# Moving the shift of four normalisations from VectorE to GpSimd, with new orders of work on every engine

## The diff under test

For each of the four normalisations, VectorE's one instruction for the shift goes, and GpSimd makes a negated mean and then the product, two small instructions. The shift is no longer in VectorE's list. Loads of x for the groups 3 to 10 are no longer issued ahead of the loop: they stand in the slots of SyncE's list, as later ones did before. Some weight loads change places, and three (q, k, v) move behind the first transpose. The lists of all engines and the use of the PSUM banks are new; with them many pieces change to an earlier part (the exponentials of the heads from part 5 to 4, the scores from 4 to 3, the features of the last layer from 7 to 6), and semaphores go from one piece to a neighbouring one.

```diff
+            def negate_mean0(g):
+                pool.wait_ge(mean_var0_done, g + 1)
+                pool.tensor_scalar(nmean0[g % 2][:, :], moments0[g % 2][:, :, 0], -1.0, 0.0, ALU.mult, ALU.add)
+
+            def shift0(g):
+                pool.wait_ge(power0_done, g + 1)
+                pool.tensor_tensor(nshift0[g % 2][:, :], nmean0[g % 2][:, :], rstd0[g % 2][:, :], ALU.mult).then_inc(shift0_done, 1)
-            def shift0(g):
-                dve.wait_ge(power0_done, g + 1)
-                dve.scalar_tensor_tensor(nshift0[g % 2][:, :], moments0[g % 2][:, :, 0], -1.0, rstd0[g % 2][:, :], ALU.mult, ALU.mult).then_inc(shift0_done, 1)
...
             def load_x(g):
-                if g < XBUF:
+                if g < FIRST_LOADS:
                     return
...
             def move0(g):
...
+                if g == 0:
+                    sp.dma_start(w_f[:, :, COL_WQ:COL_WQ + D], rows(w_q)).then_inc(w_loaded["q"], 16)
+                    sp.dma_start(w_f[:, :, COL_WK:COL_WK + D], rows(w_k)).then_inc(w_loaded["k"], 16)
+                    sp.dma_start(w_f[:, :, COL_WV:COL_WV + D], rows(w_v)).then_inc(w_loaded["v"], 16)
+                    for k in range(2, FIRST_LOADS):
+                        load(k).then_inc(x_moved[k % XBUF], 16)
```

More of the change, by code:

```diff
@@ L36 @@
 COLS = COL_WO + D
+FIRST_LOADS = 3
 W_LOADS = {"3": 48, "o": 32, "j": 16, "i": 16, "q": 16, "k": 16, "v": 16}
@@ L92, in build @@
         moments0 = pair("moments0", [P, GROUP, 2], F32)
-        vareps0, rstd0, nshift0 = (pair(n, [P, GROUP], F32) for n in ("vareps0", "rstd0", "nshift0"))
+        vareps0, rstd0, nmean0, nshift0 = (pair(n, [P, GROUP], F32) for n in ("vareps0", "rstd0", "nmean0", "nshift0"))
         relu0 = pair("relu0", [P, GROUP, D], F32)
@@ L96, in build @@
         moments1 = pair("moments1", [P, GROUP, 2], F32)
-        vareps1, rstd1, nshift1 = (pair(n, [P, GROUP], F32) for n in ("vareps1", "rstd1", "nshift1"))
+        vareps1, rstd1, nmean1, nshift1 = (pair(n, [P, GROUP], F32) for n in ("vareps1", "rstd1", "nmean1", "nshift1"))
         relu1 = pair("relu1", [P, GROUP, D], F32)
@@ L100, in build @@
         moments2 = pair("moments2", [P, GROUP, 2], F32)
-        vareps2, rstd2, nshift2 = (pair(n, [P, GROUP], F32) for n in ("vareps2", "rstd2", "nshift2"))
+        vareps2, rstd2, nmean2, nshift2 = (pair(n, [P, GROUP], F32) for n in ("vareps2", "rstd2", "nmean2", "nshift2"))
         relu2 = pair("relu2", [P, GROUP, D], F32)
@@ L104, in build @@
         moments3 = pair("moments3", [P, GROUP, 2], F32)
-        vareps3, rstd3, nshift3 = (pair(n, [P, GROUP], F32) for n in ("vareps3", "rstd3", "nshift3"))
+        vareps3, rstd3, nmean3, nshift3 = (pair(n, [P, GROUP], F32) for n in ("vareps3", "rstd3", "nmean3", "nshift3"))
         relu3 = pair("relu3", [P, GROUP, D], F32)
@@ L148, in build @@
         ps = [ctx.enter_context(nc.psum_tensor(f"ps{k}", [P, BANK], F32)) for k in range(BANKS)]
-        f0_ps = ps[5]
-        r0_ps = ps[4]
+        f0_ps = ps[2]
+        r0_ps = ps[7]
         p0_ps = ps[3]
[L152 to L157, removed]
-        v_ps = ps[6]
[L159 to L170, removed]
+        s0_ps = ps[3]
+        ag0_ps = ps[4]
+        ag1_ps = ps[0]
+        m1_ps = ps[4]
+        q_ps = ps[0]
+        k_ps = ps[1]
+        v_ps = ps[6]
+        sc0_ps = ps[1]
+        sc1_ps = ps[5]
+        sc2_ps = ps[2]
+        sc3_ps = ps[7]
+        sh0_ps = ps[6]
+        sh1_ps = ps[0]
+        pr_ps = ps[3]
+        f30_ps = ps[4]
+        f31_ps = ps[5]
+        r3_ps = ps[6]
+        p3_ps = ps[3]
+        s3_ps = ps[3]
         sc_ps = [sc0_ps, sc1_ps, sc2_ps, sc3_ps]
@@ L208, in build @@
         update0_1_done = sem("update0_1_done")
-        stats1_0_done = sem("stats1_0_done")
+        add_feat0_done = sem("add_feat0_done")
+        stats1_1_done = sem("stats1_1_done")
         mean_var1_done = sem("mean_var1_done")
@@ L213, in build @@
         shift1_done = sem("shift1_done")
-        norm1_1_done = sem("norm1_1_done")
+        norm1_0_done = sem("norm1_0_done")
         relu_hi1_done = sem("relu_hi1_done")
@@ L222, in build @@
         keep_agg_1_done = sem("keep_agg_1_done")
+        split_agg_1_done = sem("split_agg_1_done")
         message_1_done = sem("message_1_done")
@@ L230, in build @@
         shift2_done = sem("shift2_done")
-        norm2_0_done = sem("norm2_0_done")
+        norm2_1_done = sem("norm2_1_done")
+        add_out_bias_done = sem("add_out_bias_done")
         rows_hi2_done = sem("rows_hi2_done")
@@ L274, in build @@
         update2_1_done = sem("update2_1_done")
-        stats3_1_done = sem("stats3_1_done")
+        stats3_0_done = sem("stats3_0_done")
         mean_var3_done = sem("mean_var3_done")
@@ L279, in build @@
         shift3_done = sem("shift3_done")
-        norm3_1_done = sem("norm3_1_done")
+        norm3_0_done = sem("norm3_0_done")
         rows_hi3_done = sem("rows_hi3_done")
@@ L287, in build @@
         logit_rows3_done = sem("logit_rows3_done")
-        leaky3_1_done = sem("leaky3_1_done")
+        leaky3_0_done = sem("leaky3_0_done")
         row_max3_done = sem("row_max3_done")
@@ L320, in _ @@
             sp.dma_start(bqk[:, :], b_qk).then_inc(bias_loaded, 16)
+            sp.dma_start(w_f[:, :, COL_WO:COL_WO + D], rows(w_o)).then_inc(w_loaded["o"], 16)
+            sp.dma_start(bv_col[:, :], b_v).then_inc(w_loaded["o"], 16)
+            sp.dma_start(w_f[:, :, COL_W3:COL_W3 + D], rows(w3)).then_inc(w_loaded["3"], 16)
+            sp.dma_start(w3t_f[:, :, :], rows(w3_t)).then_inc(w_loaded["3"], 16)
+            sp.dma_start(a3_f[:, :, :], rows(a3)).then_inc(w_loaded["3"], 16)
             sp.dma_start(b1_row[:, :], b1.partition_broadcast(P)).then_inc(bias_loaded, 16)
             sp.dma_start(bo_row[:, :], b_o.partition_broadcast(P)).then_inc(bias_loaded, 16)
[L323 to L327, removed]
+            load(1).then_inc(x_moved[1 % XBUF], 16)
             sp.dma_start(w_f[:, :, COL_WJ:COL_WJ + D], rows(w_j)).then_inc(w_loaded["j"], 16)
             sp.dma_start(w_f[:, :, COL_WI:COL_WI + D], rows(w_i)).then_inc(w_loaded["i"], 16)
[L330 to L335, removed]
             def load_x(g):
-                if g < XBUF:
+                if g < FIRST_LOADS:
                     return
@@ L377, in slot @@
                 at(3, move2)
-                at(0, move0)
                 at(5, move_out)
                 at(6, move3)
+                at(0, move0)
                 at(7, store_x)
@@ L441, in feat0 @@
                 pe.wait_ge(move0_done[g % 2], 16 * (g // 2) + 16)
+                if g >= 4:
+                    pe.wait_ge(split_head_2_done, g - 3)
                 for b in range(GROUP):
@@ L518, in make_key @@
                     pe.wait_ge(w_split, W_TURN.index("k") + 1)
-                if g < graph_groups - 1:
-                    pe.wait_ge(update1_1_done, g + 2)
+                if g >= 1:
+                    pe.wait_ge(split_head_0_done, g)
                 for e in range(KC):
@@ L533, in make_value @@
                 if g >= 1:
-                    pe.wait_ge(update2_1_done, g)
+                    pe.wait_ge(split_out_0_done, g)
                 for b in range(GROUP):
@@ L562, in head_sum_0 @@
             def head_sum_0(g):
+                if g >= 2:
+                    pe.wait_ge(leaky3_0_done, g - 1)
                 for h in range(HEADS):
@@ L572, in head_sum_1 @@
                 pe.wait_ge(move_heads_lo_done[g % 2], 16 * (g // 2) + 16)
-                pe.wait_ge(split_value_done, g + 1)
+                if g < graph_groups - 3:
+                    pe.wait_ge(split_agg_1_done, g + 4)
                 for h in range(HEADS):
@@ L613, in feat3_1 @@
                 if g < graph_groups - 2:
-                    pe.wait_ge(split_head_0_done, g + 3)
+                    pe.wait_ge(split_head_1_done, g + 3)
                 for c in range(KC):
@@ L621, in logit_rows3 @@
                 pe.wait_ge(keep_feat3_1_done, g + 1)
+                if g < graph_groups - 2:
+                    pe.wait_ge(split_value_done, g + 3)
                 logit_rows(r3_ps, g3[g % 2], 257).then_inc(logit_rows3_done, 1)
@@ L640, in slot @@
             def slot(at):
[L641 to L649, removed]
+                at(5, head_sum_0)
+                at(1, gat_sum0)
                 at(2, message_0)
-                at(1, gat_sum0)
-                at(5, head_sum_1)
-                at(5, head_sum_0)
                 at(7, turn_probs3_0)
@@ L657, in slot @@
                 at(7, gat_sum3)
+                at(4, make_value)
                 at(3, make_query)
+                at(5, project_0)
+                at(5, project_1)
                 at(3, make_key)
                 at(0, feat0)
-                at(5, project_0)
-                at(5, project_1)
                 at(6, feat3_0)
+                at(6, feat3_1)
+                at(0, logit_rows0)
+                at(1, aggregate_1)
+                at(6, logit_rows3)
+                at(1, aggregate_0)
```

(148 more changed lines are left out.)

130 lines of the change are left out of this document (43 added, 87 removed).

## The computation

```
h = relu(layernorm(x)); x = x + gat0(h)            # one-head graph attention, softmax over neighbours
h = relu(layernorm(x)); x = x + messages(h)        # deg*(h Wi + b) + A (h Wj)
h = relu(layernorm(x)); x = x + attention(h)       # 8 heads, masked softmax, output projection
h = relu(layernorm(x)); x = x + gat3(h)            # graph attention, 256 features
layernorm(x) = (x - mean) / sqrt(var + 1e-5)
```

## The kernel as it stood

| | |
|---|---|
| median of three runs | 1240.56 us (1239.69 to 1240.86) |
| the profiled execution: its own time / its span | 1239.11 us / 1237.3 us |
| TensorE matmul busy | 1114.0 us (90%) |
| VectorE busy | 1135.2 us (92%) |
| ScalarE busy | 1107.4 us (90%) |
| GpSimd busy | 828.1 us (67%) |
| the chain that ended last | VectorE 51%, ScalarE 31%, TensorE 7%, DMA 5%, issue 4% |

### Profiler output for the unedited kernel

How to read it: one execution, slowest core, us unless ns; L and a number is a source line. 1 busy time by engine, 2 the same in 40 slices (tenths; PEclk the granted TensorE clock), 3 DMA queues, 4 the chain that set the end, 5 groups by cost and what they waited for, 6 DMA issues and landing times.

```text
span 1237.3 us, 39816 instructions
## 1 busy us (share of the span) xinstructions
PE 1114.0 (90%) x15256; PEld 921.2 (74%) x15256; DVE 1135.2 (92%) x3549; ACT 1107.4 (90%) x3337; POOL 828.1 (67%) x966
## 2 busy tenths in 40 slices
PE   3688999999999999999999999999999999999875
PEld 2466787777778777877877777777787778778753
DVE  3599999999999999999999999999999999999962
ACT  2489999999999999999999999999999999999862
POOL 2577777767777776767677677767777776777511
PEclk9899999999999999999999999999999999999986
DMA  6135787776787678777767777887787688867752
GB/s 197 35 78 121 138 136 138 156 159 131 149 158 151 130 159 159 140 137 163 152 129 159 154 142 138 160 155 136 148 155 145 140 154 152 143 144 154 140 120 52
DMA packets 575934, 173.33 MB, mean 140 GB/s; under 512 B 539648, under 2 KB 575744, under 8 KB 575744
## 3 DMA queue, kind: packets, MB, share of 16 engines
q1 hardware_dynamic: 574976, 170.46, 70.2%
q10 hardware_dynamic: 768, 0.33, 0.1%
HBM read 19.73 MB, written 16.78 MB: 30 GB/s over the span
## 4 chain that ended last, share of the span: by engine, by line
DVE 51%; ACT 31%; PE 7%; DMA 5%; issue 4%; SPq 1%; POOL 1%; POOLq 0%; DVEq 0%
ACT ps L1116 5%; ACT ps L1128 5%; DVE head_nmax L856 3%; ACT relu L1035 3%; DVE agg_lo L803 3%; DVE agg_lo L809 3%; DVE query_lo L844 3%; DMA mix_t<-mix_rows 3%; ACT relu L1155 2%; DVE head_lo L870 2%; DVE key_lo L848 2%; DVE head_lo L882 2%; DVE head_lo L878 2%; DVE head_lo L874 2%; ACT relu L1158 2%
## 5 line engine op out<-in xcount | busy, mean ns | idle before, releaser
L397 PE MATMUL ps<-w_hi,h_t 128*128 128x256 f16 (+2 forms) x768 | 189.1, 258 | 13.0 <-DMA h_t<-h_rows 12.7
L398 PE MATMUL ps<-w_lo,h_t 128*128 128x256 f16 (+2 forms) x768 | 188.5, 257 | 0.0
L399 PE MATMUL ps<-w_hi,h_t 128*128 128x256 f16 (+2 forms) x768 | 188.4, 257 | 0.0
L1254 POOL TENSOR_TENSOR rstd<-vareps,minus_half 128x2 f32<-128x2 f32 x64 | 44.9, 702 | 148.0 <-DVE vareps L795 148.0
L397 PE MATMUL ps<-w_hi,agg_hi 128*128 128x256 f16 x512 | 140.5, 274 | 0.0
L398 PE MATMUL ps<-w_lo,agg_hi 128*128 128x256 f16 x512 | 140.1, 274 | 0.0
L399 PE MATMUL ps<-w_hi,agg_lo 128*128 128x256 f16 x512 | 140.0, 273 | 0.0
L399 PE MATMUL ps<-h_t,w_lo 128*128 128x256 f16 x512 | 139.9, 273 | 0.0
L397 PE MATMUL ps<-h_t,w_hi 128*128 128x256 f16 x512 | 139.9, 273 | 0.0
L398 PE MATMUL ps<-h_t,w_hi 128*128 128x256 f16 x512 | 139.8, 273 | 0.0
L1288 POOL TENSOR_TENSOR rstd<-vareps,minus_half 128x2 f32<-128x2 f32 x64 | 44.9, 701 | 121.4 <-DVE vareps L932 121.4
(11 more groups left out here) (187 smaller groups left out, 5086.9 us busy)
## 6 DMA issues: line engine op xcount, KB each, us to landing
x<-in_x SPq DMA_DIRECT2D x64, 256.0 KB, 3.2
out<-x SPq DMA_DIRECT2D x64, 256.0 KB, 2.3
h_t<-h_rows SPq DMA_TRANSPOSE x192, 3.0
head_t_hi<-head_hi SPq DMA_TRANSPOSE x64, 4.7
head_t_lo<-head_lo SPq DMA_TRANSPOSE x64, 4.1
mix_t<-mix_rows SPq DMA_TRANSPOSE x64, 3.3
w_f<-in_w_o SPq DMA_DIRECT2D x1, 256.0 KB, 4.5
w3t_f<-in_w_t SPq DMA_DIRECT2D x1, 256.0 KB, 4.3
```

Source lines behind the costliest of these rows:

```text
L397: pe.matmul(o, lh, rh, start=start, stop=False)
L398: pe.matmul(o, lh, rl, start=False, stop=False)
L399: return pe.matmul(o, ll, rh, start=False, stop=stop)
L1254: pool.tensor_tensor(rstd1[g % 2][:, :], vareps1[g % 2][:, :], minus_half[:, :], ALU.pow).then_inc(power1_done, 1)
```

## Measured

The kernel after takes 1192.46 us, the median of four runs (1184.8 to 1194.74), against 1240.7 us before in the same comparison.

What follows compares the result with a forecast made beforehand. It took three nearly full engines, VectorE first, to hold the steady stretch, with ScalarE and TensorE remaining after the change. 1240.6 less 23 us (steady slots) and 3 us (filling) gave about 1214 us, range 1194 to 1237 us.

Steps and rivals of the forecast that it cites:

- the hop of the result: Shift's way to ScalarE: it loses a hop from GpSimd to VectorE; no size given.
- VectorE is held first, and the change takes it off: Steady stretch: VectorE, busy 154.7 of 160 us, is fullest; without the shifts it is no longer the tightest engine.
- The shifts hold VectorE for 1.38 us a slot: Steady slot: four shifts hold VectorE 483 + 416 + 337 + 148 ns, all of it taken off.
- VectorE at 142 of 160 us: Steady stretch: 9 slots give back 12.4 us, leaving VectorE at about 142 of 160 us.
- ScalarE's work unchanged, and half of its idle time, 0.4 us a slot, 23 us: Steady slots: ScalarE's 152.8 us of work stays; losing half its 7.2 us idle per 160 us saves about 23 us.
- The half: Steady slots: half of the about 46 us limit counted, since ScalarE takes turns with VectorE and TensorE.
- The prediction's slot of 17.8 us: Steady stretch before: each shift occurs 36 times in 640 us, so a slot takes about 17.8 us.
- 3 us from the filling: Filling: fewer loads of x stand ahead of the first transposes, counted as 3 us.
- nothing from the end: End of the kernel: the sum, 1240.6 - 23 - 3, has no term for it.
- GpSimd's price: GpSimd per slot: eight added instructions at 0.2 us each add 1.6 us to 12.9 us busy, which fits.
- The rival in which each costs as much as the power's 0.70 us: GpSimd then needs 18.5 us a slot, time about 1275 us; chance of slower by over 0.2%: 0.13.

## Afterwards

### Why the prediction was right in kind and too small

**The main cause: the shift stood still on VectorE behind GpSimd's instructions, and VectorE was the fullest engine.** Each engine works through a fixed list of pieces, and one round of it is a slot, in which one more group of two graphs is begun. With the shift alone moved to GpSimd, in the old lists, the kernel took 1197.25 us, ratio 0.9649 (0.9629 to 0.9668): 43 of the 48 us. With VectorE making the same four shifts again, into tiles that nobody reads, it took 1260.69 us; with four reciprocals of the same 128x2 size in their places it took 1199.63 us. So neither the number of VectorE's instructions counted nor the hop of the result, but the time for which the shift held VectorE. Of the three shifts that were long in the kernel before, 184 of 192 records begin inside a 128x512 instruction of GpSimd and end 2 to 21 ns after it; the other eight took 144 to 163 ns. The shift reads two tensors from the SBUF, the moments and the power's result. The same operation with one of its two tensors in PSUM took 0.47 us inside the addition that held the shift after it, and was not held. That the second SBUF input is the reason was still not isolated by a run: the shift also reads the moments in steps of two elements, where the reciprocals read adjacent ones.

The Trainium skill states the rule for two inputs in "SBUF — State Buffer", section "Who interferes with whom": a VectorE instruction with two inputs from the SBUF contends with a GpSimd instruction that reads the SBUF, and the one that comes second waits for the whole of the other. The traces agree for the shift that comes second: it took 0.42 us where its start fell late in a 1.27 us addition of GpSimd, 0.91 us where it fell early, while a reciprocal with one input took 0.15 us inside the same addition.

**"VectorE is held first, and the change takes it off": right.** VectorE fell from 618 to 613 us of busy time in 640 us while a slot became 0.6 us shorter, and its share of the chain that ended last fell from 51% to 5%.

**"The shifts hold VectorE for 1.38 us a slot": too large as a cost.** That is the sum of four durations, and on VectorE durations overlap. From its start to the next instruction's start a shift took 0.41, 0.33, 0.26 and 0.07 us in one slot, together 1.07 us, and VectorE's busy time per slot fell by 0.86 us when the shift alone was moved (618.16 / 640 x 17.97 = 17.36 us; 609.48 / 640 x 17.33 = 16.50 us). VectorE at 142 of 160 us, as forecast, was never seen; it is at 153.

**"ScalarE's work unchanged, and half of its idle time, 0.4 us a slot, 23 us": the step that failed.** The term measured 33.9 us: a slot fell from 17.97 to 17.36 us, 0.61 us, over 55 slots. Of this, 0.46 us is ScalarE's idle time, which fell from 0.82 us a slot (29.09 us of 640 at 17.97 us a slot) to 0.36 us (13.11 us of 640 at 17.36 us). The half was a guess with no row behind it, and that it came out near is luck. The other 0.15 us is busy time of ScalarE itself, 17.15 us a slot before and 17.00 us after, which the sum had taken as fixed; why it fell was not tried. No new list was needed for any of it: with the shift alone moved, a slot took 17.33 us, with 0.28 us of ScalarE's idle time left. The prediction's slot of 17.8 us was a little short too: some of its rows count 35 shifts in 640 us and not 36, and the slot measured 17.97 us.

**"3 us from the filling" and nothing from the end: too small, and the other half of the miss.** The filling up to the ninth group gave 8.9 us, and the stretch from the last group's start to the end 5.0 us, which the sum had put at nothing without a reason. With the shift alone moved they gave 3.9 us and 2.6 us. In the new lists the loads account for 8.5 of the 8.9 us, in one trace of each kernel: with the loads of before, the ninth group came at 133.4 us instead of 124.9 us. But that kernel took 1189.22 us, not more than the 1192.46 us of the full change, so that the shorter filling shortens the whole is not shown. Of the shortfall of 21.8 us against the 47.8 us measured in the spans, 10.9 us lie in the slots, 5.9 us in the filling and 5.0 us in the end.

**GpSimd's price: right.** The estimate of 0.2 us for each of the eight small instructions was measured at 0.19 to 0.20 us, 1.5 us per slot, and GpSimd came to 521 of 640 us. The rival in which each costs as much as the power's 0.70 us, with 1275 us, did not occur.

**What stays open.** Lists, banks and loads together are worth the rest, from 1197.25 to 1192.46 us, about half of the spread of the full change's own runs (1184.8 to 1194.74 us). They were not separated beyond the run with the old loads, and the new lists with the shift back on VectorE, at 1266.71 us, were slower than the kernel before, which shows that the lists do nothing for a shift on VectorE, not what they give without it. That ScalarE, 98% busy, is what now holds the slot at 17.36 us was not tried; the chain of the kernel after has TensorE at 46% and ScalarE at 33%.

### What to carry to other kernels

Look in VectorE's lines for small instructions whose median is two or three times their shortest over the run (here 483 ns against 151 ns, 416 against 144, 336 against 148), and lay them beside GpSimd's in the timeline: if they end with GpSimd's instructions, moving them to GpSimd removes the stall along with the work, even when GpSimd needs two instructions and 0.39 us where VectorE needs 0.15 us unhindered. Price such an instruction by the distance between starts, and not by its duration, and test the price with an instruction of the same size in the same place that does not meet the stall. When the fullest engine is relieved, the slot can fall nearly to what the next one needs; a discount on that gain needs a row too.

### What was not expected of the hardware

An unhindered small instruction on VectorE was nearly free in a full list: four reciprocals a slot, 0.61 us by their durations (155, 154, 154 and 144 ns), added 0.10 us of busy time per slot (613.57 / 640 x 17.31 = 16.60 us against 16.50 us), and the next instruction started 0.07 us after the start of one. The kernel with them took 1199.63 us, against 1197.25 us without.

An instruction with one SBUF input was held as well. In the kernel after, the sum with eps of the second normalisation, which took 158 to 170 ns before, has a median of 384 ns, and in the slot shown it ends with GpSimd's instruction (512.54 beside 512.51 us). Its line (shortest, median and longest in ns), and then the timeline:

```profile
L791 DVE TENSOR_SCALAR vareps<-moments x64: 159/384/927, 27.7 to 1103.5; 128x2 f32<-128x2 f32 x64
```

```profile
512.15 0.39 DVE L791 TENSOR_SCALAR vareps<-moments 128x2 f32<-128x2 f32 x1
...
511.89 0.62 POOL L1232 TENSOR_SCALAR h_rows<-relu 128x512 f16<-128x512 f32 x1 [0.47 <-ACT relu L1006]
```

This is not new with the lists. In the kernel before, one sum with eps that began in a 128x512 instruction took 559 ns, but nearly all of them fell between GpSimd's instructions or, 58 times, inside a power of two columns, where they took 156 to 160 ns. What sets this instruction apart from the reciprocals, which were not held inside the addition, was not tried here; the number of inputs does not, since both have one. The shift and this sum read the moments in steps of two elements, and the reciprocals adjacent ones.
